# Graph attention layer on one core: A2 products for three units together, id spreads behind the q products, id copies on ScalarE

**Profile.** One profiled execution on the slowest core, in us unless ns is written; L12 is line 12 of the kernel. 1 busy time (PEld: TensorE's weight loads), 2 busy tenths in 40 slices (PEclk: granted clock), 3 DMA queues, 4 the chain that ended last, 5 costly groups with the idle time before them and its releaser, 6 DMA issues. The chain is left out here.

```text
span 6014.8 us, 147634 instructions
## 1 busy us (share of the span) xinstructions
PE 4941.3 (82%) x37917; PEld 3835.8 (64%) x37917; DVE 4273.0 (71%) x11290; ACT 2873.8 (48%) x6430; POOL 3193.9 (53%) x3405
## 2 busy tenths in 40 slices
PE   7656666666666669999999999998799998999999
PEld 4545455545555556666666666666466665999998
DVE  7544444444444458878887887887688888899999
ACT  5333333333333335555555555554244444788887
POOL 2777777777777777777777777777100000000000
PEclk9877888888888889999999999999899999999999
DMA  7877656666564457666766666665566564999999
GB/s 216 243 251 250 205 171 199 197 198 200 198 199 161 142 173 208 204 204 203 206 203 203 205 204 201 206 204 175 140 148 148 149 148 122 263 275 274 275 276 257
DMA packets 1770277, 1218.41 MB, mean 203 GB/s; under 512 B 622292, under 2 KB 1640528, under 8 KB 1770211
## 3 DMA queue, kind: packets, MB, share of 16 engines
q1 hardware_dynamic: 1601393, 762.08, 49.4%
q0 software_dynamic: 154752, 449.19, 20.5%
q10 hardware_dynamic: 14066, 6.41, 0.4%
HBM read 629.52 MB, written 587.74 MB: 202 GB/s over the span
## 5 line engine op out<-in xcount | busy, mean ns | idle before, releaser
L1051 POOL DMA_INDIRECT slots<-rows,slot_i x3224 | 3106.5, 964 | 996.8 <-issue 954.4
L1103 PE MATMUL ps_row<-win,mixed 128*128 128x256 f32 x6448 | 1892.0, 427 | 755.5 <-ACT rows L1182 755.4
L1103 PEld LDWEIGHTS ps_row<-win,mixed 128*128 128x128 f32 x6448 | 1277.4, 214 | 961.0 <-ACT rows L1182 794.0
L1182 ACT ACTIVATE rows<-ps_row 128x512 f32<-128x512 f32 x1612 | 936.1, 596 | 652.9 <-PE ps_row L1103 639.3
L836 ACT ACTIVATE low<-ps_z 128x512 f32<-128x512 f32 x882 | 526.6, 597 | 1113.9 <-PE ps_z L717 627.0
L1826 PE MATMUL ps_y<-v_rows,spot 128*128 128x128 f32 x7056 | 872.7, 281 | 48.4 <-ACT spot L1948 44.7
L1826 PEld LDWEIGHTS ps_y<-v_rows,spot 128*128 128x128 f32 x7056 | 831.2, 192 | 89.8 <-DVE spot L2093 54.3
L2093 DVE TENSOR_SCALAR spot<-iota_f,v_rows,weight 128x128 f32<-128x128 f32 x2646 | 751.5, 345 | 58.5 <-DMA v_rows<-slots 36.5
L853 DVE TENSOR_SCALAR onehot<-ps_lo,part 128x512 bf16<-128x512 f32 x882 | 658.8, 747 | 184.7 <-PE ps_s L789 122.9
L862 DVE TENSOR_TENSOR mid<-low,ps_z 128x512 f32<-128x512 f32 x882 | 599.8, 680 | 200.7 <-ACT low L836 200.7
L717 PE MATMUL ps_z<-onehot,q_bits 128*128 128x512 bf16 (+1 forms) x2940 | 736.5, 366 | 1.6 <-DVE q_bits L751 1.6
(11 more groups left out here) (169 smaller groups left out, 5383.2 us busy)
## 6 DMA issues: line engine op xcount, KB each, us to landing
u_rows<-slots SPq DMA_DIRECT2D x882, 258.0 KB, 2.9
v_rows<-slots SPq DMA_DIRECT2D x784, 258.0 KB, 3.9
slots<-no_row SPq DMA_DIRECT2D x202, 544.0 KB, 3.2
edges<-edge_attr_dram SPq DMA_DIRECT2D x403, 256.0 KB
slots<-rows,slot_i POOLq DMA_INDIRECT x3224
win<-kv_tab SPq DMA_DIRECT2D x403, 64.0 KB
v_rows<-slots SPq DMA_DIRECT2D x196, 129.0 KB, 3.4
q_rows<-q_tab SPq DMA_DIRECT2D x196, 64.0 KB, 2.4
```

The costliest lines, as they stand in the source:

```text
L1051: pool.indirect_dma_start(slots_tab[h], bass.IndirectOffsetOnAxis(slot_i[:, u, j:j + 1], 0), rows[:, u, j, :], None).then_inc(scattered[u] ...
L1103: last = pe.matmul(ps_row[:, k % 2, j % 2, :], mixed[:, u % 2, j, :], win[:, u, :], start=True, stop=True)
L1182: nc.scalar.activation(rows[:, u, 2 * k:2 * k + 2, 0:2 * U0].rearrange("p j (a c) -> p j a c", a=2)[:, :, :, 0:D], ps_row[:, k % 2, :, :]. ...
```

**Timings so far.**

| what | before |
|---|---|
| median of three runs | 6014.7 us (6012.15 to 6015.27) |
| profiled execution, its own time | 6016.6 us |
| profiled execution, span | 6014.8 us |
| busy over the span: PE, DVE, ACT, POOL | 82%, 71%, 48%, 53% |
| 4500 to 4800 us: PE, DVE, ACT busy | 294.1, 252.9, 122.6 us of 300 |
| the same: granted clock, DMA share, GB/s | 1.00, 0.60, 148 |
| three q products (L717) in the chain of waits, at 5065.71 us | 0.65 us |
| ScalarE's table load (L1967) in the chain, at 5101.36 us | 1.28 us |
| 5130 to 5200 us: PE, DVE, ACT busy | 67.4, 64.4, 56.4 us of 70 |
| the same: granted clock, DMA share, GB/s | 1.00, 1.04, 267 |

**Reference program.**

```python
h = jnp.maximum(_layernorm(x, axis=-1), 0.0)          # node_features, 128 wide
q, k, v = h @ Wq + bq, h @ Wk + bk, h @ Wv + bv
eh = edge_attr_64 @ We + be
attn_in = jnp.concatenate([q[src], k[tgt], eh], axis=-1)
hmid = jax.nn.leaky_relu(attn_in @ A1 + b1, 0.2)
scores = jax.nn.leaky_relu(hmid @ A2 + b2, 0.2)       # A2: 128 x 8
w = jax.nn.softmax(scores.mean(axis=-1), axis=0)      # over all edges
out = jax.ops.segment_sum(w[:, None] * v[tgt], src, num_segments=num_nodes)
y = (h @ Wn + bn) + out
return x + gamma * (y - mu(y)) / jnp.sqrt(var(y) + 1e-5) + beta
```

**Change tried.** In the second table's scoring stage `heads` is no longer called for one unit in each step, but for three units in every third step, with `mid` kept in nine buffers in place of three; in that step they stand first. `spread_lo` for the unit three ahead stands behind `make_z` and not ahead of it. `local_ids`, the bf16 copy of the ids, is made by ScalarE right after `scale_z`. The counts on `stepped` are fitted to this. The masks are made at the start of the stage and in steps of the first pair; the first half of the scores is masked and reduced in the last pair, the second half masked as its scores are taken. An early small exponential comes before the wait for the maximum, the exponentials and their negatives are made in two parts (the first eight blocks, then the rest), and the total of the exponentials is inverted behind the first units of the sum.

The diff, cut to its core:

```diff
@@ -675,7 +676,7 @@
 
         def heads_count(o, i, k):
 
-            return i * PU + k + (1 if o.h == 0 else 4)
+            return i * PU + (k + 1 if o.h == 0 else k // BATCH * BATCH + 7)
 
         def z_count(o, i, k):
 
@@ -684,7 +685,7 @@
         def sum_count(o, i, k):
 
             n = i * (PU // BATCH) + k // BATCH
-            return n + 1 if o.h == 0 else n * BATCH + 9
+            return n + 1 if o.h == 0 else n * BATCH + 10
 
         def spread_lo(pe, o, i, k):
 
@@ -824,8 +825,13 @@
         def take_scores(dve, o, i):
 
 
+            at = bass.ds(i * CHUNKS + o.h * HELD, CHUNKS)
             dve.wait_ge(o.sum_made, sum_count(o, i, PU - 1))
-            nc.vector.tensor_copy(score[:, bass.ds(i * CHUNKS + o.h * HELD, CHUNKS)], o.ps_sum[:, P:P + CHUNKS]).then_inc(o.scored, 1)
+            if o.h == 0:
+                nc.vector.tensor_copy(score[:, at], o.ps_sum[:, P:P + CHUNKS]).then_inc(o.scored, 1)
+            else:
+                dve.wait_ge(mask_chain, 2)
+                nc.vector.tensor_tensor(score[:, at], o.ps_sum[:, P:P + CHUNKS], weight[:, at], ALU.add).then_inc(o.scored, 1)
 
         def scale_z(act, o, i, k):
 
@@ -836,13 +842,15 @@
             nc.scalar.activation(o.low[:, k % n, :, :], o.ps_z[:, k % o.ps_z.shape[1], :, :], ACT.Copy, scale=SLOPE
                                  ).then_inc(o.low_ready, 1)
 
-        def local_ids(dve, o, i, k):
-
-            g = i * PU + k
-            dve.wait_ge(o.u_in[k % RING], i * 16 + 16)
+        def local_ids(eng, o, i, k):
+
+            eng.wait_ge(o.u_in[k % RING], i * 16 + 16)
             if past_pair(i, k - 3):
-                dve.wait_ge(o.lo_spread, spread_count(o, i, k - 3))
-            nc.vector.tensor_copy(o.lo_b[:, k % 3, :], o.u_rows[:, k % RING, :, 0]).then_inc(o.lo_ready, 1)
+                eng.wait_ge(o.lo_spread, spread_count(o, i, k - 3))
+            if o.h == 0:
+                nc.vector.tensor_copy(o.lo_b[:, k % 3, :], o.u_rows[:, k % RING, :, 0]).then_inc(o.lo_ready, 1)
+            else:
+                nc.scalar.activation(o.lo_b[:, k % 3, :], o.u_rows[:, k % RING, :, 0], ACT.Copy).then_inc(o.lo_ready, 1)
 
         def one_of(dve, o, i, k):
 
...
@@ -1527,7 +1537,7 @@
                 o = Scores(h=1,
                            u_rows=tmp("u_rows", [P, RING, UNIT, U0]), lo_b=tmp("lo_b", [P, 3, UNIT], BF16), q_rows=tmp("q_rows", [P, 2, D]),
                            q_rest=tmp("q_rest", [P, D]), q_bits=tmp("q_bits", [P, 2, BITS, D], BF16),
-                           onehot=tmp("onehot", [P, 3, UNIT, P], BF16), low=tmp("low", [P, 3, UNIT, P]), mid=tmp("mid", [P, 3, UNIT, P]),
+                           onehot=tmp("onehot", [P, 3, UNIT, P], BF16), low=tmp("low", [P, 3, UNIT, P]), mid=tmp("mid", [P, PU, UNIT, P]),
                            raised=tmp("raised", [P, P]), kept=tmp("kept", [P, P]),
                            ps_lo=psum1("ps_lo", [P, 3, UNIT, P]), ps_z=psum1("ps_z", [P, 3, UNIT, P]), ps_s=psum1("ps_s", [P, 512]),
                            ps_sum=psum1("ps_sum", [P, 512]),
...
@@ -1731,9 +1742,9 @@
                     nc.gpsimd.tensor_tensor(xb[0:n, b, :], x_rows[0:n, b, :], beta_b[0:n, :], ALU.add).then_inc(xb_ready, 1)
 
                 def with_slots():
-                    pool.wait_ge(mask_chain, 4)
+                    pool.wait_ge(top_found, 3)
                     nc.gpsimd.partition_all_reduce(top_all[:], top[:], P, RMAX).then_inc(top_spread, 1)
-                    pool.wait_ge(exp_ready, 1)
+                    pool.wait_ge(exp_ready, 2)
                     nc.gpsimd.partition_all_reduce(total_all[:], total[:], P, RADD).then_inc(sum_spread, 1)
                     unit_steps(pool, add_beta)
 
@@ -1804,15 +1815,16 @@
             def _(pe):
                 def score_step(i, k):
 
-                    if has_pair(i, k + 3):
-                        spread_lo(pe, o, *pair_at(i, k + 3))
+                    if k % BATCH == 1 and past_pair(i, k - BATCH - 4):
+                        sum_heads(pe, o, *pair_at(i, k - BATCH - 4))
+                    if k % BATCH == 1 and past_pair(i, k - 4):
+                        for m in range(BATCH):
+                            heads(pe, o, *pair_at(i, k - 4 + m))
                     if has_pair(i, k + 1):
                         last = make_z(pe, o, *pair_at(i, k + 1))
-                    if k % BATCH == 0 and past_pair(i, k - 2 * BATCH):
-                        sum_heads(pe, o, *pair_at(i, k - 2 * BATCH))
-                    if past_pair(i, k - 1):
-                        last = heads(pe, o, *pair_at(i, k - 1))
-                    last.then_inc(stepped, 1)
+                        if has_pair(i, k + 3):
+                            last = spread_lo(pe, o, *pair_at(i, k + 3))
+                        last.then_inc(stepped, 1)
 
                 def sum_step(i, k):
                     if not has(i, k):
@@ -1835,7 +1847,10 @@
                     last.then_inc(stepped, 1)
                     make_z(pe, o, 0, 0).then_inc(stepped, 1)
                     nine_steps(pe, score_step)
-                    score_step(NP, 0)
+                    sum_heads(pe, o, NP - 1, PU - 1 - BATCH)
+                    for m in range(BATCH):
+                        last = heads(pe, o, NP - 1, PU - BATCH + m)
+                    last.then_inc(stepped, BATCH)
                     sum_heads(pe, o, NP - 1, PU - 1).then_inc(stepped, BATCH)
                     unit_steps(pe, sum_step)
 
@@ -1916,9 +1931,11 @@
             def _(act):
                 def score_step(i, k):
                     scale_z(act, o, i, k)
+                    if has_pair(i, k + 4):
+                        local_ids(act, o, *pair_at(i, k + 4))
                     q_on_act(act, o, i, k)
-                    if k % BATCH == 1 and past_pair(i, k - 2):
-                        raise_heads(act, o, *pair_at(i, k - 2))
+                    if k % BATCH == 2 and past_pair(i, k - 3):
+                        raise_heads(act, o, *pair_at(i, k - 3))
 
                 def root(i, k):
 
@@ -1935,6 +1952,20 @@
                     t, b = i * 2 + (k // UNITS - 1), (k // UNITS - 1) % 2
                     act.wait_ge(o_ready, t + 1)
                     act.dma_start(out[bass.ds(t * P, P), :], o_sb[:, b, :]).then_inc(o_out[b], 16)
+
+                def part_of(table, n):
+
+                    b0, b1 = ((0, SOON), (SOON, NT))[n]
+                    return table[:].rearrange("p (h q) -> p h q", h=PIECES)[:, :, b0 * PART:b1 * PART]
+
+                def raise_weights(n):
+
+                    nc.scalar.activation(part_of(weight, n), part_of(score, n), ACT.Exp, bias=shift[:, 0:1], scale=1.0 / H,
+                                         accum_out=total[:, n:n + 1]).then_inc(exp_ready, 1)
+
+                def negate_weights(n):
+
+                    nc.scalar.mul(part_of(minus, n), part_of(weight, n), -1.0).then_inc(minus_ready, 1)
 
                 def place_last(i, k):
 
@@ -1952,25 +1983,34 @@
                 def sum_step(i, k):
                     if has(i, k + BUNCH):
                         place_last(*unit_at(i, k + BUNCH))
+                    if known(i) and i == 0 and k == BUNCH:
+                        act.wait_ge(exp_ready, 2)
+                        negate_weights(1)
+                    if known(i) and i == 0 and k == 2 * BUNCH:
+                        act.wait_ge(minus_ready, 2)
                     if has(i, k):
                         root(i, k)
                         store(i, k)
 
                 def with_slots():
-                    q_top(act, o, 0, 0)
+                    for k in range(4):
+                        local_ids(act, o, 0, k)
+                        if k == 2:
+                            q_top(act, o, 0, 0)
                     q_middle(act, o, 0, 0)
                     nine_steps(act, score_step)
                     raise_heads(act, o, NP - 1, PU - 1)
+                    nc.scalar.activation(ready_exp[:], eps[:], ACT.Exp)
                     act.wait_ge(top_spread, 1)
                     nc.scalar.mul(shift[:], top_all[:], -1.0 / H).then_inc(shifted, 1)
                     act.wait_ge(shifted, 1)
-                    nc.scalar.activation(weight[:], score[:], ACT.Exp, bias=shift[:, 0:1], scale=1.0 / H, accum_out=total[:]
-                                         ).then_inc(exp_ready, 1)
+                    raise_weights(0)
                     act.wait_ge(exp_ready, 1)
-                    nc.scalar.mul(minus[:], weight[:], -1.0).then_inc(minus_ready, 1)
+                    negate_weights(0)
                     act.wait_ge(minus_ready, 1)
                     for k in range(BUNCH):
                         place_last(0, k)
+                    raise_weights(1)
                     unit_steps(act, sum_step)
                     act.wait_ge(y_chain, TR * 5 + 3)
                     nc.scalar.activation(y_std[:], y_mv[:, 1:2], ACT.Sqrt, bias=eps[:, 0:1]).then_inc(y_std_ready, 1)
@@ -2064,26 +2104,50 @@
                     q_on_dve(dve, o, i, k)
```

(91 more changed lines are left out.)

**Outcome.** The kernel now needs 1.6% less time.

The changed kernel takes 5919.6 us (median of 6 runs, 5918.1 to 5920.9), the kernel before 6015.1 us in the same comparison: a ratio of 0.9842, 95% interval 0.9831 to 0.9852. It is 95 us faster. The spans of the profiled executions are 5917.4 us and 6014.8 us.

A forecast was written before the change was run, and what follows sets the result against it. The prediction took TensorE to set the scoring stage's pace. It summed 441 x 0.17 = 75 us there and net 14 us at the join to 89 us less: 5926 us, range 5885 to 5965.

The forecast's parts named there:

- TensorE as the bound: Middle of the second scoring stage: TensorE, busy 98% of the time against VectorE's 84%, sets the pace.
- The saving of each unit: Second scoring stage: 0.18 us a unit at best, 0.17 as likely, over 441 units 75 us.
- fill and drain: A2 products on TensorE: some 0.15 us beside 0.21 us of streaming; once in three units saves 2/3 of it.
- The turn: TensorE going from q products to 32-column products: about 0.1 us; once in three units saves 2/3 of it.
- The copies off VectorE: Scoring stage: id copies leaving VectorE, where they delayed some id spreads by 0.2 to 0.3 us, save 0.03 us a unit.
- The way to the other side: Scoring: VectorE one step ahead idles in TensorE's long step, TensorE waits in short ones; 1.95 us a unit, 6032 us; slower 0.06.
- The join: Between scoring and the sum: masking, half the maximum and the table load leave it; net 14 us saved.
- 11.7 and 1.3 us off: At the join: masking and half of the maximum, 11.7 us, leave it, and the table load of 1.3 us.
- the mask pieces: Parts of the masking moved inside the scoring stage, said to cost about 2 us there.
- The splitting of the exponentials: At the join: starts the sum some 5 us earlier, but ScalarE pays most back behind the first units.

**Why the prediction was right, and where a step of it was off.**

**The main cause.** The kernel is 95 us faster mainly since TensorE, which sets the pace of the second scoring stage, makes the products with A2 for three units in one go and spends less time on them and on the turns around them. Over 441 units the stage fell from 832.7 to 749.0 us, 84 us; some 54 us of it are the products (0.12 us a unit), 5 us the spreads and some 25 us waits for the id copies (estimates from the times a unit below). With the new join alone the kernel took 6002.5 us; with the spreads moved and the id copies on ScalarE as well, but the A2 products still in each unit, 5998.4 us; with the products for three units and either one of the two other parts, 5915.9 or 5918.0 us. So the products in threes are worth 79 us with both other parts in place (5998.4 to 5919.6 us), and some 85 us together with either one of them (6002.5 to 5915.9 or 5918.0 us), on one condition that is told below. The 79 us are more than the 54, as with the spreads next to the products in each unit the turns cost more: 0.10 us in front of the products, and 0.05 us behind them.

**TensorE as the bound: right.** It was busy 98% of the middle of the stage before and 99% after, and VectorE waits for it in both.

**The saving of each unit, said to be 0.16 us for the products and 0.03 us for the rest: right in the whole, 0.196 us measured (1.880 to 1.684 us).** In three units the time from start to start is, before: products 3 x 0.36, two turns of 0.09 between q and A2 products (0.74 for 0.65 us), and 0.22 us for the sum of heads with a turn in it, 1.48 us; after: 0.27 us for that sum with the turn, 0.80 us for the 24 records of products and 0.04 us more in the transposes and q products behind them, 1.11 us. That is 0.37 us, 0.12 us a unit and not 0.16. The part of it that was called fill and drain came as forecast: three times 0.36 less 0.80 us is 0.28 us, 0.09 us a unit for a forecast of 0.10. The turn is the term that was too dear: 0.03 us a unit for a forecast of 0.07, since 0.05 us of it moved to the sum of heads and 0.04 us to the transposes behind. The spreads, 0.23 us each in the mean ahead and 0.22 us behind, give 0.01 us a unit more. The remaining 0.06 us a unit stood in front of the spreads, in steps in which they waited for VectorE's copy; it is twice what was forecast. The groups of the kernel before, 4400 to 4900 us, show half of it as idle time:

```profile
L696 PE MATMUL ps_lo<-ident_b,lo_b 128*128 128x128 bf16 x1064 | 105.5, 222 | 9.8 <-DVE lo_b L845 7.5
```

From the start of the A2 products to the spread behind them it is 0.36 us in two thirds of these 266 units, 0.67 or 0.68 us in the 30 units where a wait for the copy is shown, and 0.44 to 0.49 us in 58 more; that these 58 waited for the copy too is argued and not shown.

The Trainium skill, page "TensorEngine Tiling (Array Packing)", section Key Properties, says that a change of the tiling mode drains TensorE. This case's trace is in line with it: 0.74 us instead of 0.65 us for three q products when 32-column products come next, though no run here tells the drain from another cost of the turn. The Trainium skill, page "TensorE: Matmul & The Clock Gate", section "Step-by-step: what each phase is for", says that one matmul's drain overlaps the fill of the next when they stand back to back. The trace is in line with it: 24 records in 0.80 us, 8 in 0.36 us, which is 0.22 us for each eight and 0.14 us once (an estimate from these two).

**The copies off VectorE as a gain of their own: this step failed in its cause.** The prediction gave 0.03 us a unit to the move of the copies. With the products in threes and the spreads behind the q products, the copies on VectorE cost nothing (5915.9 us against 5919.6 us with them on ScalarE). With the products in each unit, moving both copies and spreads gained 4 us: the waits were gone, but the transposes right behind the A2 products took 0.49 us to the q products instead of 0.44 us. The waits went because the copy was early enough for the spread, and either part does that.

**The way to the other side: it did not come in this kernel, but the mechanism is real.** The prediction named VectorE running only one step ahead, idle through TensorE's long step, with TensorE waiting in the short ones, at 1.95 us a unit and 6032 us. With the products in threes but the spreads ahead and the copies on VectorE, the kernel took 6060.3 us at 2.008 us a unit, 58 us slower than with the join alone. There TensorE waited 53.7 us in 500 us for the copies, which VectorE made 1.5 us into its part of a step, behind everything else, while a short step of TensorE lasts 1.3 us. With nothing else changed in that kernel than the copy given to ScalarE, it took 5918.0 us. What the prediction did not see is that it hangs on this one small copy: with the copy made by ScalarE, or needed 1.1 us later in the step, the wait is gone and the same long and short steps run at 1.684 us.

**The join: said to be 14 us net.** The terms as they were given (11.7 and 1.3 us off, 5 us of head start mostly paid back, 2 us for the mask pieces) add up to 11 to 13.5 us and not to 14. With the join alone the kernel is 11 us faster by the medians and 15 us by the profiled spans. The first sum product stands 5.4 us behind the last sum of heads instead of 23.6 us, and the scoring stage with the mask pieces in it is 1.8 us longer (834.4 us for 832.7 us). The splitting of the exponentials was said to be mostly paid back by ScalarE; it is paid back in full: with both parts ahead of the first unit the sum began 5.8 us later and was 6.1 us shorter, and the kernel took 5919.0 us. In the changed kernel ScalarE makes 2.98 us of exponentials after three units and 2.89 us of negatives after seven, while it has 0.82 us of work for each unit beside. What the prediction did not have is TensorE's clock: the stop of 2.24 us behind the negatives is followed by 4 us at a granted clock of 0.61 and 0.54, which costs about 1.4 us of the head start (an estimate from the records made in that time, 26 for 40).

**The sum of the terms.** 75 us for scoring against 84 us measured, 14 us for the join against 11 to 15 us: 5926 us forecast, 5919.6 us measured. The 6 us between them are small partly by luck, as a turn taken at twice its gain and waits taken at half of theirs stand against each other.

**What to carry to other kernels.**

Small products that change the array's tiling are dear at both ends; gather them over several steps when their results are not needed soon, and read the gain from start-to-start times. Doing so makes steps of unequal length, and an engine that may run only one step ahead then works against the short ones: look for whatever the short step needs first, and who makes it last. When a change has several parts, take them away one at a time and also all but one, since here two parts were worth 4 us together without the third, and either one of them turned the third from 58 us slower into some 85 us faster.

**What the runs showed of the hardware.**

- 24 records of float32 products (12 products) with 32 columns, in four column groups, held TensorE 0.80 us in one go and 3 x 0.36 us in three goes, at a granted clock of 1.00.
- The turn from 128-column bf16 products to 32-column products costs about 0.1 us whichever bf16 product stands ahead of it: 0.74 us for 0.65 us behind q products, 0.32 us for 0.22 us behind spreads. Float32 transposes right behind the 32-column products take 0.05 us more (0.49 us for 0.44 us).
- After a stop of 2.24 us in the sum stage, with TensorE busy 0.43 us of a stretch of 2 us, the granted clock fell from 1.00 to 0.61 and 0.54 in the next two stretches and was 1.00 again in the third.
- A bf16 copy of 128 x 4 takes 0.20 us on ScalarE and 0.16 us on VectorE.
